# Turned rows loaded through ScalarE's queue in four loads, evictions ahead of the rests at FFN boundaries, and a comparison split in two

## The diff under test

Three things. `xT_dram` is laid out with both halves of the rows side by side, and `load_xT` moves from SyncE, where it is eight loads behind the weight loads of unit 7, to ScalarE, where it is four loads of twice the size behind the last activation of that unit; the store keeps its instructions, and the semaphore counts 64 in place of 128 for each macro. At the boundaries after macros 4, 5 and 6, VectorE's evictions come ahead of all seven rests, not behind the first. In the first unit of such a macro the comparison is cut: two of its operations stay where they were, and `compare_rest` (one comparison and three sums) comes behind the unit's last sum.

```diff
@@ -186,7 +186,7 @@
     x2_dram = nc.dram_tensor("x2_dram", (B * L, D), F32, kind="Internal").ap()
     y_dram = nc.dram_tensor("y_dram", (B * L, D), F32, kind="Internal").ap()
     wu_dram = nc.dram_tensor("wu_dram", (JOBS, P, 2, 7, 2, P), F32, kind="Internal").ap()
-    xT_dram = nc.dram_tensor("xT_dram", (MACROS, 2, 32, SUB, 4, 4, P), F32, kind="Internal").ap()
+    xT_dram = nc.dram_tensor("xT_dram", (MACROS, 32, BSUB, 4, 4, P), F32, kind="Internal").ap()
     wd_dram = nc.dram_tensor("wd_dram", (JOBS, P, 2, D), F32, kind="Internal").ap()
     x2_rows = x2_dram.rearrange("(n p) d -> n p d", p=P)
     x2_batches, y_batches = (a.rearrange("(b s p) d -> b p s d", s=BSUB, p=P) for a in (x2_dram, y_dram))
@@ -526,15 +526,8 @@
                 sp.wait_ge(turned, SUB * (2 * macro - 1 + half))
                 for a in range(4):
                     src = halves[half][32 * a:32 * a + 32].rearrange("j s (q n) -> j (s q) n", q=4)
-                    dst = xT_dram[macro, half, :, :, :, a].rearrange("j s q n -> j (s q) n")
+                    dst = xT_dram[macro, :, SUB * half:SUB * half + SUB, :, a].rearrange("j s q n -> j (s q) n")
                     sp.dma_start(dst, src).then_inc(turned_out, 16)
-
-            def load_xT(macro):
-                sp.wait_ge(turned_out, 128 * macro)
-                for half in range(2):
-                    for q in range(4):
-                        src = xT_dram[macro, half, :, :, q].rearrange("j s a n -> j s (a n)")
-                        sp.dma_start(halves[half][32 * q:32 * q + 32], src).then_inc(xT_in, 16)
 
             def load_up(n):
                 sp.dma_start(WU[:, n % 2].rearrange("p a c j n -> p (a c j n)").bitcast(F32),
@@ -610,8 +603,6 @@
                         load_half(macro + 1, LOAD_UNITS.index(f))
                     if f in STORE_UNITS:
                         store_turned(macro + 1, STORE_UNITS.index(f))
-                    if f == BACK_UNIT:
-                        load_xT(macro + 1)
 
             rest = downs(SETS - 2, 1) + downs(SETS - 1, 0) + downs(SETS - 1, 1)
             for k in rest[:-WD_SLOTS]:
@@ -874,6 +865,12 @@
                         act.wait_ge(xd_ok, 11 * at + made)
                         act.copy(XCh[:, c, j], src[:]).then_inc(xh_ok, 1)
 
+            def load_xT(macro):
+                act.wait_ge(turned_out, 128 * macro)
+                for q in range(4):
+                    src = xT_dram[macro, :, :, q].rearrange("j s a n -> j s (a n)")
+                    act.dma_start(xn[32 * q:32 * q + 32], src).then_inc(xT_in, 16)
+
             def turned_round(macro, i):
 
                 c, src, made = ((C_P1, xT[:, 0, 0:2], 0), (C_P6, sums[:, 1], 2), (C_P5, sums[:, 0], 1),
@@ -883,7 +880,7 @@
                 if made:
                     act.wait_ge(sums_ok, 4 * (macro - 1) + made)
                 else:
-                    act.wait_ge(xT_in, 128 * macro)
+                    act.wait_ge(xT_in, 64 * macro)
                     dst = dst.rearrange("p k (g i) -> p k g i", i=32)
                 act.wait_ge(prod_ps, 7 * (MACRO_FIRST[macro] - 1) + i + 1)
                 act.copy(dst, src).then_inc(xh_ok, 1)
@@ -934,6 +931,8 @@
                     turned_round(macro + 1, 1)
                 act.wait_ge(sum_ok, 5 * n + 5)
                 act.activation(C21[:], C21[:], ACT.Silu).then_inc(sg2_ok, 1)
+                if f == BACK_UNIT and macro < MACROS - 1:
+                    load_xT(macro + 1)
                 if last:
                     waiting = late if macro >= 4 else early + late
                     for i in range(2, 7):
@@ -1035,7 +1034,7 @@
                 A11, A12, A21, A22 = (xT[:, th, 2 * kh:2 * kh + 2] for th in range(2) for kh in range(2))
                 S = [by_block(sums[:, i]) for i in range(4)]
                 made = 4 * (macro - 1)
-                dve.wait_ge(xT_in, 128 * macro)
+                dve.wait_ge(xT_in, 64 * macro)
                 dve.wait_ge(turned, BSUB * macro)
                 if part == 0:
                     dve.tensor_tensor(S[0], A22, A21, ALU.add).then_inc(sums_ok, 1)
@@ -1238,10 +1237,16 @@
             def compare(q):
                 need(dve, kept, 4 * q)
                 dve.wait_ge(ab_ok, q + 1)
-                for m in range(1, 4):
-                    first = 1 + m * (m - 1) // 2
-                    dve.tensor_tensor(cmp[:, first:first + m], ab[:, 0:m], ab[:, m:m + 1].broadcast_to([P, m, TOK]),
-                                      ALU.is_ge).then_inc(cmp_ok, 1)
+                for m in (1, 2):
+                    compare_with(m)
+
+            def compare_with(m):
+                first = 1 + m * (m - 1) // 2
+                dve.tensor_tensor(cmp[:, first:first + m], ab[:, 0:m], ab[:, m:m + 1].broadcast_to([P, m, TOK]),
+                                  ALU.is_ge).then_inc(cmp_ok, 1)
+
+            def compare_rest(q):
+                compare_with(3)
                 dve.wait_ge(cmp_ok, 3 * q + 2)
                 dve.tensor_tensor(cmp[:, 0], cmp[:, 1], cmp[:, 2], ALU.add).then_inc(win_ok, 1)
                 dve.wait_ge(win_ok, 4 * q + 1)
@@ -1270,11 +1275,15 @@
                     q = 2 * (s - 1 - SEL0) + u // 2
                     if u % 2 == 0:
                         compare(q)
+                        if u or place_in_macro(s):
+                            compare_rest(q)
                     else:
                         count_wins(q)
                         zero_losers(q, s - 1, u // 2, (0, 1))
 
             def select_late(s, u):
+                if s - 1 >= SEL0 and u == 0 and place_in_macro(s) == 0:
+                    compare_rest(2 * (s - 1 - SEL0))
                 if s - 1 >= SEL0 and u % 2:
                     zero_losers(2 * (s - 1 - SEL0) + u // 2, s - 1, u // 2, (3, 2))
 
@@ -1320,7 +1329,7 @@
                     if f in SUMS_UNITS:
                         row_sums(macro + 1, SUMS_UNITS.index(f))
                 if n + 1 in MACRO_FIRST and n + 1 < UNITS:
-                    first = 4 if macro < 4 else 1
+                    first = 4 if macro < 4 else 0
                     for i in range(first):
                         turned_rest(macro + 1, i)
                     for k in downs_after(n):
```

## What the kernel has to compute

```python
x = x + attn_ref(layernorm(x), ...)      # retention, 8 heads; then a gated FFN, 1408 hidden
x = x + ffn_ref(layernorm(x), w_gate, w_up, w_down)

# end of attn_ref
h = rmsnorm(residual, mlp_norm_w)
gate, y = jnp.split(h @ gate_w, 2, axis=-1)
return residual + gate * jax.nn.sigmoid(gate) * y @ down_w

# ffn_ref, 2048 hidden
h = jax.nn.silu(x @ w_gate) * (x @ w_up)
g = h.reshape(B, S, I // 4, 4)
_, idx = jax.lax.top_k(jnp.abs(g), 2)
mask = (pos == idx[..., 0:1]) | (pos == idx[..., 1:2])
return (g * mask).reshape(B, S, I) @ w_down
```

## The kernel as it stood

| | us |
|---|---|
| median of 3 runs | 2612.74 |
| the profiled execution's own time | 2608.08 |
| its span in the profile | 2606.3 |

### Profiler output for the unedited kernel

How to read it: one execution, slowest core, us unless ns; L and a number is a source line. 1 busy time by engine, 2 the same in 40 slices (tenths; PEclk the granted TensorE clock), 3 DMA queues, 4 the chain that set the end, 5 groups by cost and what they waited for, 6 DMA issues and landing times. The chain is left out here.

```text
span 2606.3 us, 33359 instructions
## 1 busy us (share of the span) xinstructions
PE 2569.8 (99%) x12792; PEld 2125.6 (82%) x12792; DVE 1607.3 (62%) x2256; ACT 758.9 (29%) x1104; POOL 874.3 (34%) x886
## 2 busy tenths in 40 slices
PE   7999999999999999999999999999999999999999
PEld 6888888888888888888887887888788788878887
DVE  6555445545455466655656546775887687676667
ACT  4333333333333332211213112222322322232222
POOL 1244434444444313424334233222222322222223
PEclk9999999999999999999999999999999999999999
DMA  5133333444544429779688696775577568645654
GB/s 168 66 118 129 123 139 113 120 126 128 134 113 126 128 98 328 248 254 307 219 294 267 241 304 217 274 258 206 210 268 240 198 226 289 220 169 222 236 196 137
DMA packets 286025, 511.94 MB, mean 196 GB/s; under 512 B 132944, under 2 KB 181200, under 8 KB 272080
## 3 DMA queue, kind: packets, MB, share of 16 engines
q1 hardware_dynamic: 285904, 510.35, 57.7%
HBM read 406.73 MB, written 103.55 MB: 196 GB/s over the span
## 5 line engine op out<-in xcount | busy, mean ns | idle before, releaser
L430 PE MATMUL ps<-XCh,WU 128*128 128x512 f32 x1512 | 589.6, 390 | 8.0 <-DVE U L1300 5.4
L431 PE MATMUL ps<-XCl,WU 128*128 128x512 f32 x1512 | 588.3, 389 | 0.0
L432 PE MATMUL ps<-XCh,WU 128*128 128x512 f32 x1512 | 588.3, 389 | 0.0
L740 POOL TENSOR_TENSOR hh<-C 128x512 f32<-128x512 f32 x108 | 152.1, 1408 | 805.0 <-ACT C L936 805.0
L731 POOL TENSOR_TENSOR UTl<-hh,UTh 128x512 fp32r<-128x512 f32 x216 | 294.6, 1384 | 337.0 <-ACT UTh L899 337.0
L430 PE MATMUL ps<-WD,UTh 128*128 128x512 f32 x864 | 338.4, 392 | 11.0 <-DVE res L1236 9.8
L430 PEld LDWEIGHTS ps<-XCh,WU 128*128 128x128 f32 x1512 | 283.8, 188 | 71.7 <-DVE U L1300 7.1
L432 PE MATMUL ps<-WD,UTl 128*128 128x512 f32 x864 | 337.4, 391 | 0.0
L431 PE MATMUL ps<-WD,UTh 128*128 128x512 f32 x864 | 337.4, 390 | 0.0
L432 PEld LDWEIGHTS ps<-XCh,WU 128*128 128x128 f32 x1512 | 283.8, 188 | 58.8
L431 PEld LDWEIGHTS ps<-XCl,WU 128*128 128x128 f32 x1512 | 283.9, 188 | 58.6
(11 more groups left out here) (137 smaller groups left out, 3766.4 us busy)
## 6 DMA issues: line engine op xcount, KB each, us to landing
WU<-wu_dram SPq DMA_DIRECT2D x108, 1792.0 KB, 7.3
WD<-wd_dram SPq DMA_DIRECT2D x216, 512.0 KB, 5.3
xT_dram<-stage SPq DMA_DIRECT2D x56, 256.0 KB, 5.0
stage<-xT_dram SPq DMA_DIRECT2D x56, 256.0 KB, 8.7
xt<-L_attn_hidden_states SPq DMA_DIRECT2D x32, 256.0 KB, 2.6
x_dram<-rc SPq DMA_DIRECT2D x32, 256.0 KB, 2.0
wu_dram<-stage SPq DMA_DIRECT2D x64, 128.0 KB, 2.2
wu_dram<-bl SPq DMA_DIRECT2D x64, 128.0 KB, 2.1
```

Of the source, the lines that this page charges most:

```text
L430: pe.matmul(dst, lh, rh, start=start, stop=False, skip_group_check=True)
L431: pe.matmul(dst, lh, rl, start=False, stop=False, skip_group_check=True)
L432: return pe.matmul(dst, ll, rh, start=False, stop=stop, skip_group_check=True)
L740: pool.tensor_tensor(hh[:, s % 2, u, 1], C21[:], C22[:], ALU.mult).then_inc(hh2_ok, 1)
```

## Forecast, written ahead of the run

The prediction took TensorE, busy for 99% of the span, to bound the stage. Evictions 6.3, comparison split 1.4 and loads 4 us summed to 11.7 us; 2612.7 - 11.7 gave about 2601 us, range 2597 to 2608.

## On the chip

The edit cost 0.57% of the run time.

The changed kernel took 2625.05 us (median of 5 runs: 2624.09, 2624.23, 2625.05, 2631.26, 2631.62) against 2612.36 us for the kernel before (median of 5 runs, 2610.93 to 2613.62). By the medians it is slower by 12.7 us, where 11.7 us less were forecast; the ratio of the means is 1.0057, 95% interval 1.0041 to 1.0073. The profiled execution of the changed kernel took 2631.26 us, one of its two longest, and that of the kernel before 2608.08 us, so the two traces lie further apart (23.2 us by their spans) than the medians.

The account below looks back on a forecast made before the run.

Parts of the forecast that it names:

- That TensorE bounds the stage, and only its waits can be given back: Whole stage: TensorE is busy for 99% of the span, and only what it waits for can be given back.
- Evictions first, 6.3 us: Last three boundaries: evictions ahead of the operand rests start about 2.2 us sooner, giving 3 x 2.1 = 6.3 us.
- Comparison split, 1.4 us: First unit after a boundary: four of six comparison operations moved behind the sum at line 1310 take away about 1.4 us.
- Loads, 4 us back: Turned-row loads: issued from ScalarE they start some 4 us sooner; about 4 of TensorE's 5.4 us waiting for U return.
- The strongest way to the other side, 2615 us: Seven boundaries: ScalarE's copy late, transfers collide with weight loads, 2 us each, 14 against 11.7 us; slower has chance 0.04.
- now overlap the weight loads more: Turned-row loads: same bytes, more overlap with weight loads, so about 4 us of the 5.4 us for U come back.

## Review

### Why the prediction was wrong

**Main cause.** Moving the loads of turned rows to ScalarE's queue made them late, because there they take turns, piece by piece, with the weight loads of SyncE's queue. VectorE's wait for them rose from 40.5 to 69.7 us, and TensorE's wait behind it, for VectorE's first sum of a unit's products (U), from 5.4 to 26.4 us, with a stretch at 1.2 GHz after each of the four long ones. With the changed kernel's four loads put back into SyncE's queue alone, the kernel took 2602.9 us against 2608.5 us for the kernel before; with nothing but the old eight loads moved to ScalarE it took 2638.3 us. That it is the turns with the weights: with ScalarE's queue kept but two up-weight loads of each macro cut to 64 KB, the wait for the rows was 14.2 us and the time 2592.4 us; and with the weights in full but the rows issued at the early moment in SyncE's queue, the wait for them was 22.3 us.

**That TensorE bounds the stage, and only its waits can be given back: right, but one-sided.** New waits were the danger. A wait of 4.7 us or more also cost about 3.5 us of half clock behind it; of the five waits of 2.1 to 2.4 us that the kernel before had in the two FFNs, two had a shorter such stretch behind them (mean clock 0.97 from 1810 to 1860 us and 0.95 from 2560 to 2610 us; over the whole span 0.998, then 0.994). The forecast counted waits at their length.

**Evictions first, 6.3 us: right.** The forecast was that TensorE would wait 2.1 us less at each of three boundaries if VectorE added the finished half to `res` before it made the operand rests. The wait for res fell by 6.7 us, from 9.8 to 3.1 us, all of it at these boundaries.

**Comparison split, 1.4 us: right.** Four comparison operations were to move behind a sum that TensorE waited for. That wait went from 1.4 us to none. The two changes of order alone took 7.7 us off the kernel before (2601.6 against 2609.4 us), as much as the two terms together, 6.3 + 1.4. That it agrees to the tenth is luck: the interval is 6 to 12 us.

**Loads, 4 us back: this step failed.** Of TensorE's 5.4 us of waits for U it gave 4 us back: issued from ScalarE the loads start some 4 us sooner, "so most of that wait goes". At the first load they were issued 5.0 us sooner, and the last data were there 7.0 us later. The step took the time of issue for the thing that sets the landing and the time of the transfer for fixed. In one queue the rows stood behind weights already asked for and ahead of the next up weights: these started at 1060.04 us, and the last row piece was through at 1061.77 us. In two queues they got 0.27 of the 2.14 MB that moved in the seven us from 1044 us on, and their last pieces met the next up weights: one piece of 2048 bytes for one of 14336, 0.62 us for each, until 1068.6 us. The forecast had the sign of this in a clause ("now overlap the weight loads more") and priced it at 1.4 us. It came to 21.0 us of waits for U and some 10 us of clock in the profiled execution, which was one of the two longest. By the medians the loads cost about 20 us: 12.7 us more, and the 7.7 us that the new order gave.

**The strongest way to the other side, 2615 us: the right collision, half named.** This case against the forecast took 2 us for each of seven boundaries, and slower had a chance of 0.04. It put part of the loss on ScalarE's copy coming late, and that did not happen: at the first load the copy of the next unit's first product stood at 1049.36 us, 1049.38 us before. It had the transfers collide with weight loads, which was right, but not which of them would be late. In the changed kernel the rows were, and 2 us for each of seven boundaries was too little: four waits came to 24.0 us.

**Four loads in place of eight: no difference seen.** With the new order and four loads of twice the size from SyncE in the old place the kernel took 2602.9 us, ratio 0.9973 (0.9956 to 0.9991), beside 0.9965 (0.9953 to 0.9977) with the new order and the eight: the two intervals overlap.

**An early issue has no room either.** With the four loads in SyncE's queue at the early moment, the wait for rows fell to 22.3 us, but TensorE waited 25.7 us for down weights and the kernel took 2629.6 against 2608.5 us. The DMA engines are full in this stretch (pieces of 5.99 MB from 1043 to 1063 us, 103% of 16 engines' time), so the order of the transfers decides, and the old place, behind the down weights that are wanted first, was the best of those tried with all the weights loaded.

Left open: which DMA engines keep the last pieces, and why those fall behind. Nor does any run price the clock apart from the waits.

### What to carry to other kernels

Where the DMA engines are busy for nearly the whole of a stretch, moving a load to another issuing engine changes its rank and not the work: in one queue the loads start in the order in which they were issued; in two they took turns here, and the load with the short pieces lost. Before moving one, list what is in flight from its issue to its use, with bytes and piece lengths, and ask which of them has to be in time. On a kernel bound by TensorE, price a new wait of about 5 us or more above its length, since the clock falls with it (some 3.5 us for each here).

### What was not expected of the hardware

- Two queues shared the DMA time by pieces and not by bytes where both had work: at the end of the first load one piece of 2048 bytes (0.08 us), one of 14336 (0.535 us), and so on, at 0.62 us for a pair.
- The tail sets the landing. In the first FFN the last piece came 21 to 26 us after the first, while 90% of the pieces of each load had ended within 16 us.
- Waits of 4.7 to 6.9 us on TensorE were each followed by half clock, 0.93 over the 50 us around them.
